# Latent attention in a two-layer decoder: router logits at the end of the turn, routed split behind the division, residual's square on ScalarE

## The edit

Three steps are moved. The router logits of `older` go from behind the scores to the end of TensorE's turn, and for blocks 0 to 4 they are written into the key bank T0 instead of T1; waits on their reader move with them. The split of `older` goes on VectorE behind the softmax division, and on ScalarE behind the exponentials. The sum of squares of the residual goes from VectorE to the end of ScalarE's turn, and VectorE's mean square goes into the next turn, behind the maxima. In the diff, cut to its core, comments name the function a wait is in.

```diff
@@ helper: where the logits of turn i go
+        def lg_bank(i):
+            return T[0][:, 0:E0] if i < NB - 3 else T[1][:, 256:256 + E0]
@@ GpSimd, turn()
-                if before and router(older):
-                    low(*router(older))
                 if far and far[0] is MLA0:
                     a0(*far)
+                if before and router(older):
+                    low(*router(older))
@@ ScalarE
+            def residual_square(ph, i):
+                wait(act, ph, "z_sb", i, 1)
+                wait(act, ph, "hms", i)
+                apart(act, "act")
+                act.activation(junk[:, :], z[:, :], ACT.Square, accum_out=hrm[:, 0:1]).then_inc(sems["hsq"], 1)
@@ ScalarE, turn()
-                if before and router(older):
+                if before and router(older) and not now:
                     high(*router(older))
...
                 if now:
                     weigh(*now, 0)
                     weigh(*now, 1)
+                if before and router(older) and now:
+                    high(*router(older))
                 if router(old):
                     router_xt(*router(old))
...
                 if early_t(far):
                     x_t(*far)
+                if before and before[0] is MLA0:
+                    residual_square(*before)
@@ VectorE, logits()
-                dve.tensor_tensor(lg0[:, i, :], T[1][:, 256:256 + E0], R["rb"][:, :], ALU.add).then_inc(sems["lg_sb"], 1)
+                dve.tensor_tensor(lg0[:, i, :], lg_bank(i), R["rb"][:, :], ALU.add).then_inc(sems["lg_sb"], 1)
@@ VectorE, d2(), the branch of MLA0
                     dve.tensor_tensor(at(X, i), z[:, :], at(X, i), ALU.add).then_inc(sems["xh"], 1)
-                    dve.tensor_tensor_reduce(out=junk[:, :], in0=z[:, :], in1=z[:, :], scale=1.0, scalar=0.0,
-                                             op0=ALU.mult, op1=ALU.add, accum_out=hrm[:, 0:1]).then_inc(sems["hsq"], 1)
-                    wait(dve, ph, "hsq", i, 1)
-                    dve.tensor_scalar(hrm[:, 1:2], hrm[:, 0:1], 1.0 / D, EPS, ALU.mult, ALU.add).then_inc(sems["hms"], 1)
                     return
...
+            def mean_square(ph, i):
+                wait(dve, ph, "hsq", i, 1)
+                wait(dve, ph, "hpw", i)
+                dve.tensor_scalar(hrm[:, 1:2], hrm[:, 0:1], 1.0 / D, EPS, ALU.mult, ALU.add).then_inc(sems["hms"], 1)
@@ VectorE, turn()
                 if now:
                     maxima(*now)
-                if before and router(older):
+                if router(old):
+                    mean_square(*old)
+                if before and router(older) and not now:
                     bits(*router(older))
                     logits(*router(older))
...
                     divided(*before)
                 if far and far[0] is MLA0:
                     a0(*far)
+                if before and router(older) and now:
+                    bits(*router(older))
...
                 if before:
                     d2(*before)
+                if before and router(older) and now:
+                    logits(*router(older))
@@ TensorE, f2() of MLA0, keys(), drained(1), router_xt()
-                    wait(pe, ROUTE0, "lg_sb", i - 3)          # f2
+                wait(pe, ROUTE0, "lg_sb", i - 4)              # keys
+                    wait(pe, ROUTE0, "lg_sb", NB - 3)         # drained, part 1
-                wait(pe, ph, "lg_sb", i)                      # router_xt
+                if i > NB - 3:
+                    wait(pe, ph, "lg_sb", i)
@@ TensorE, logits()
                 wait(pe, ph, "rt_sb", i, 1)
-                over_k(T[1][:, 256:256 + E0], lambda k: rtT[:, k, :], lambda k: w[:, k, :]).then_inc(sems["lg_ps"], 1)
+                if i < NB - 3:
+                    wait(pe, MLA0, "rope_a", min(i + 5, NB))
+                over_k(lg_bank(i), lambda k: rtT[:, k, :], lambda k: w[:, k, :]).then_inc(sems["lg_ps"], 1)
```

More of the change, by code:

```diff
@@ L543, in turn @@
                     plus_bias(*after)
+                if far and far[0] is MLA0:
+                    a0(*far)
                 if before and router(older):
                     low(*router(older))
-                if far and far[0] is MLA0:
-                    a0(*far)
                 if now and now[0] is MLA0:
```

## The program it belongs to

```python
def rmsnorm(x, w):
    rms = jax.lax.rsqrt(jnp.mean(x * x, axis=-1, keepdims=True) + EPS)
    return w * rms * x

# attention: latent keys and queries, rotary halves, causal softmax, output projection
h = x + attention(rmsnorm(x, ln1_w), ...)
out = h + moe(rmsnorm(h, ln2_w), ...)

def moe(x, ...):
    shared = expert_ffn(x, sh_gate, sh_up, sh_down)
    logits = x @ router_w + router_b          # 7 routed experts, top 2
    ...
```

## Baseline

| what | value |
|---|---|
| time, median of 3 (lowest, highest) | 750.96 us (750.44, 755.4) |
| the profiled execution: its own time, its span | 751.8 us, 749.9 us |
| busy share over the span: PE, DVE, ACT, POOL | 91%, 72%, 42%, 11% |
| PE busy in 213.40 to 224.10 us, a turn of latent attention | 10.03 of 10.70 us |
| DVE, ACT, POOL busy in the same stretch | 8.76, 4.97, 4.03 us |
| granted TensorE clock in all of the latent attention | 1.00 |
| sum of squares of the residual on DVE, L1222 | 1.30 us (0.42 in the last block) |
| ScalarE's square of the same shape, L578, and its accumulator read | 0.41 and 0.19 us |
| mean square on DVE, L1225, median | 0.154 us |
| power and multiply that make H on POOL, L492 and L522, medians | 0.555 and 0.615 us |

### Profiler output for the unedited kernel

One profiled execution on the slowest core, in us unless ns is written; L12 is line 12 of the kernel. 1 busy time (PEld: TensorE's weight loads), 2 busy tenths in 40 slices (PEclk: granted clock), 3 DMA queues, 4 the chain that ended last, 5 costly groups with the idle time before them and its releaser, 6 DMA issues.

```text
span 749.9 us, 15698 instructions
## 1 busy us (share of the span) xinstructions
PE 681.1 (91%) x5692; PEld 554.4 (74%) x5692; DVE 537.7 (72%) x1089; ACT 317.6 (42%) x603; POOL 85.6 (11%) x126
## 2 busy tenths in 40 slices
PE   6999999989999889995788669999999999999994
PEld 4777778877777568882454547888888888888884
DVE  2687667767888766767687575677777777777776
ACT  2444456653553543432555453334333333333331
POOL 0000111112443410001243110000000000000001
PEclk9999999999999999998999988999999999999998
DMA  8500000000000004301000102243334433443321
GB/s 291 203 2 2 1 2 23 23 2 2 1 2 2 1 3 127 99 28 43 1 2 1 43 1 59 57 124 99 98 101 125 117 98 98 113 119 110 98 77 56
DMA packets 19329, 46.01 MB, mean 61 GB/s; under 512 B 2949, under 2 KB 7173, under 8 KB 19278
## 3 DMA queue, kind: packets, MB, share of 16 engines
q1 hardware_dynamic: 19278, 45.31, 20.5%
HBM read 43.96 MB, written 1.35 MB: 60 GB/s over the span
## 4 chain that ended last, share of the span: by engine, by line
PE 76%; DVE 12%; ACT 5%; issue 4%; DMA 1%; POOL 1%; SPq 0%; DVEq 0%; ACTq 0%; POOLq 0%
PE T L1491 26%; PE S L1491 23%; PE OB L1491 13%; PE M L1491 10%; ACT PT L686 2%; DVE fm L1034 1%; ACT mv L629 1%; PE S L1666 1%; DVE X L1336 1%; PE OB L1697 1%; DVE mxp L1134 1%; DVE moved L1143 1%; DVE OU L1159 1%; DVE bst L1343 1%; DMA w_o<-in_w_o 1%
## 5 line engine op out<-in xcount | busy, mean ns | idle before, releaser
L757 ACT ACTIVATE hidh<-PT 128x512 fp32r<-128x512 f32 x82 | 52.1, 635 | 116.3 <-DVE PT L1313 116.3
L1491 PE MATMUL S<-blkl,hidh 128*128 128x256 f32 x328 | 93.3, 284 | 2.7 <-DVE hidl L1318 2.7
L1491 PE MATMUL S<-blkh,hidh 128*128 128x256 f32 x328 | 92.8, 283 | 0.0
L1491 PE MATMUL S<-blkh,hidl 128*128 128x256 f32 x328 | 92.8, 283 | 0.0
L763 ACT ACTIVATE SM<-T 128x512 f32<-128x512 f32 x82 | 49.1, 598 | 101.1 <-PE T L1491 101.1
L1491 PEld LDWEIGHTS S<-blkl,hidh 128*128 128x128 f32 x328 | 62.5, 191 | 7.0 <-ACT hidh L757 3.1
L1134 DVE TENSOR_REDUCE mxp<-S 128x8 f32<-128x1024 f32 x48 | 56.6, 1221 | 15.2 <-PE S L1491 15.2
L1491 PEld LDWEIGHTS S<-blkh,hidh 128*128 128x128 f32 x328 | 62.6, 191 | 3.7 <-issue 0.2
L1491 PE MATMUL T<-HTl,blkh 128*128 128x512 f32 x164 | 65.1, 397 | 0.0
L1491 PE MATMUL T<-HTh,blkl 128*128 128x512 f32 x164 | 65.1, 397 | 0.0
L1491 PE MATMUL T<-HTh,blkh 128*128 128x512 f32 x164 | 65.0, 396 | 0.0
(11 more groups left out here) (261 smaller groups left out, 1493.6 us busy)
## 6 DMA issues: line engine op xcount, KB each, us to landing
PR<-route_w SPq DMA_DIRECT2D x62, 256.0 KB, 3.8
blk<-in_blocks SPq DMA_DIRECT2D x41, 384.0 KB, 4.0
PR<-route_w SPq DMA_DIRECT2D x6, 512.0 KB, 4.0
CTXT<-in_ctxT SPq DMA_DIRECT2D x1, 1024.0 KB, 8.4
CTX<-in_ctx SPq DMA_DIRECT2D x1, 1024.0 KB, 11.9
out<-X SPq DMA_DIRECT2D x4, 256.0 KB, 2.2
X<-in_x SPq DMA_DIRECT2D x1, 768.0 KB, 6.6
w_qk<-in_w_qk SPq DMA_DIRECT2D x2, 256.0 KB, 3.9
```

Of the source, the lines that this page charges most:

```text
L757: act.activation(hidh[half][:, :], hidm[half][:, :], ACT.Copy).then_inc(s_hh, 1)
L1491: return pe.matmul(out_, lhsT, rhs, start=start, stop=stop, **kw)
```

## Measured

The kernel now needs 0.65% more time.

The changed kernel took 754.6 us (median of 20 runs, 752.17 to 760.84), the kernel before in the same sessions 751.01 us (20 runs). The ratio is 1.0065, with a 95% interval of 1.0046 to 1.0083: slower by about 4.9 us by the ratio (the two medians themselves differ by 3.6 us). The profiled execution of the changed kernel took 760.84 us with a span of 758.9 us, the longest of its 20; before, it was 751.8 and 749.9 us. So the two spans, 9.0 us apart, are not to be compared as wholes; stretches of them are.

What follows compares the result with a forecast made beforehand. The latent attention was taken as bound by TensorE, with a short hole in each turn. The sum was 750.96 - 1.7 (turns) + 1.8 (stall) + 2.75 (late H) = 753.8 us, expected between 749.7 and 757.0 us.

Steps and rivals of the forecast that it cites:

- Turns shorter by 0.42 us, four times: Latent attention: router logits moved into TensorE's hole are nearly free, four turns save about 0.4 us each, 1.7 in all.
- The stall of 1.8 us ahead of the shared expert: Last full turn: the shared expert's first matmul waits for logits, 2.0 us late, a small hole takes back 0.2.
- The last H late by 2.75 us: Drain: the last block's square stands behind ScalarE's table load, H ends near 272.5 us instead of 269.75.
- the sum ended at H: Drain: the chain to routing runs through H, so the late square was said to cost 2.75 us.
- The stated risk: ScalarE's tail, 1.0 us longer, delays next scores in seven full turns by 0.6 us each: about 759 us.

Runs made afterwards that it cites:

- second set of ten: The changed kernel run again with nothing altered, beside the kernel with the filled wait: 757.56 us (10 runs), ratio to before 1.0074 (1.0038 to 1.0110).

## Looking back

### Why the prediction was right, and where its sum fell short

The forecast was 753.8 us, slightly slower and within 1%; the kernel took 754.6 us and is slower by a factor of 1.0065. The direction and the reasons for it held; the forecast's own ratio, 1.0038, is below the measured interval, and one term was missing. That the median is only 0.8 us from the forecast is partly luck: the medians differ by 3.6 us, where the ratio says 4.9 and the forecast said 2.8 us.

- **The main cause.** The change is slower because the last block's sum of squares, moved to the end of ScalarE's turn, stands there behind ScalarE's older steps and a table load of 1.28 us. The normed residual H of that block comes 2.7 us later (24.84 instead of 22.13 us behind the last scores, measured with the other delay of the drain taken out), TensorE waits 3.25 us for it instead of 0.83, and the matmuls behind that wait run at the lower clock level, which costs another 2.1 us. With only this square put back on VectorE the kernel took 751.68 us, and its drain, from the last scores to the first statistics of the first mixture, was 6.3 us shorter than the changed kernel's; 1.5 us of that are a second stretch of lower clock, whose cause is open ("Not settled" below). The stall ahead of the shared expert costs 1.8 us, about what the shorter turns give back. With both the square and the last full turn's logits put back, the slowdown was gone: ratio 1.0008 against 1.0065, with intervals that don't touch.
- **Turns shorter by 0.42 us, four times: right.** The logits were to fill a hole at the end of TensorE's turn. The turns went from 11.45 to 11.03 us, 1.68 us in all, where 1.7 was forecast. With the logits alone put back they were 11.45 us again, so neither the square nor the split taken from VectorE's path has a share.
- **The stall of 1.8 us ahead of the shared expert: right.** In the last full turn there is no hole, and the first matmul of the shared expert must wait until VectorE has read the logits, behind two adds. It started 2.2 us late, 0.2 more than forecast, since 0.36 us passed from the end of VectorE's read to the matmul; a hole behind it took 0.4 back, not the 0.2 of the forecast. With the stall left and the last square undone, the drain was 1.8 us longer than before the change.
- **The last H late by 2.75 us: right**, 2.7 measured. The square was 0.40 and 0.19 us as its like elsewhere; the power took 0.93 instead of 0.56 us. The table load isn't the whole delay: of the 3.75 us from the square's input to its start, the load and its call are 1.4 us. Put ahead of the load alone, which no run tried, the square would by these numbers (2.7 - 1.4) still leave H about 1.3 us late, an estimate. The Trainium skill, "ScalarE: Activation LUTs", What ACT_TABLE_LOAD costs, has about 1.28 us for the load itself and about 2.66 us for a switch with its drain; the trace agrees with 1.28 us for the load, but the next instruction started 1.30 us behind its start, and here the trace decides.
- **The step that failed: the sum ended at H.** "The chain to routing runs through H, so this costs 2.75 us" took the work behind H at its old speed and put the lower clock at nothing. From H to the transposes of the routing weights it took 9.95 to 10.22 us in each of the four profiles with the late square and the wait left as it is, and 7.75 to 7.89 us in each of the three without the late square. With these 2.1 us the sum is -1.7 + 1.8 + 2.7 + 2.1 = 4.9 us, which is what the ratio says of 751.0 us. To the tenth that is chance: single executions of the changed kernel lie between 751.98 and 760.89 us.
- **Not settled.** A second stretch of lower clock, 1.5 us, came in both profiles of the changed kernel, in the one with twelve matmuls put into the wait for H and in the one with all logits put back, and not in the other four. It came without the stall too, so the stall isn't its cause. It may be why medians of the changed kernel range from 754.6 to 757.56 us. It may also belong to the single execution and not to the kernel: those four profiles were taken of the longest execution of their kernel or the second longest (760.84, 760.89, 758.65 and 759.54 us), and in its second set of ten the changed kernel has four executions at 751.98 to 753.91 us and six at 757.39 to 760.89 us, with none between. The profiles of the two kernels whose last square is on VectorE were, by contrast, of their shortest and second shortest execution (749.75 and 747.8 us), so it rests on these two and on the kernel before that no half clock follows an H that comes in time. No run told what brings the second stretch.
- **The stated risk** was a longer tail of ScalarE's turn delaying all full turns by 0.6 us. It didn't: ScalarE has the split, the transposed router input and the square at its end, and the turns are at 11.03 us. The forecast priced that risk at about 759 us; seven turns of 0.6 us on 753.8 us are 758.0 us.

With both delays taken out of the drain (the last full turn's logits and the last square where they were before the change) the kernel took 751.0 us, ratio 1.0008 (0.9977 to 1.0038), with a trace 1.5 us shorter from the third latent block to the end of the first mixture: a gain too small to be seen in the time.

### What to carry to other kernels

A step moved to the end of a turn, into a hole, is free only in turns that have the hole: look at the last turn and at the drain one by one, since there the same code stands behind other neighbours (here a table load, and a reader that the next matmul waits for). And a new wait of TensorE is to be priced with the slower matmuls that may follow it: here 2.4 us more of waiting brought 2.1 us more behind it. The repair is local: keep the old order in the last turn alone. Here it removed the loss, and no gain on the kernel before was measured with it.

### What the runs showed of the hardware that was not expected

- Matmuls of 128x512 took 0.63 us at a granted clock of 0.50 and 0.39 to 0.40 us at 1.00. Twelve matmuls put into the wait for the last H kept the clock up for about 3 us longer, yet it fell all the same, with TensorE waiting 0.48 and 0.71 us in between.
- GpSimd's power of one column took 0.93 us where VectorE started a float32 subtraction of 128x512 with two inputs 0.16 us ahead of it, and 0.55 to 0.59 us where it did not. The Trainium skill, "GPSIMD Engine Reference", section 1 (Specifications), says that the two engines share their SBUF interfaces and contend when VectorE has two SBUF inputs; the traces agree, in all five profiles where the two met.
- ScalarE's next instruction started 0.02 us behind the end of the table load (271.87 + 1.28 = 273.15, then 273.17 us).
